# A shared expert moved from the expert blocks into the attention stage of a fused transformer layer

## What was changed

- The shared expert is computed in the first stage, for group t-8: two products of 512 columns give its two hidden parts transposed (`ps_sa`, `ps_sb`, in the bank of `ps_kv`); silu is z * 0.5 * (1 + tanh(z / 2)), with tanh on ScalarE and two passes on VectorE; then four products with w2s into `ps_z`; VectorE adds x1.
- A queue row grows from 132 to 260 words: x1, x1 plus the shared part, scores and number. The scatter stands one step later in GpSimd's order and waits for the sum as well.
- The blocks do the two routed experts alone, and add to the second half of the row. `ps_hT` and `ps_o` have two banks each in turn.
- ScalarE, not VectorE, copies the transposed x1 out of PSUM (`x1T`). The two `keep_warm` calls of each step of the first stage go. Some phases stand elsewhere in the engines' orders, and some semaphores are shared.

```diff
+ROW = 2 * D + 4
 # VectorE, first stage
-                if gate:
-                    gate_input(h, rh)
+                if late:
+                    gate_slots(t - 8, (r - 8) % RING)
+                    shared_hidden(t - 8)
                 if soft:
                     scores(g)
...
+            def shared_hidden(h):
+                dve.wait_ge(s_sht, done(h, 1))
+                dve.scalar_tensor_tensor(sh_u[:], sh_t[:], 1.0, ps_sa, ALU.add, ALU.mult).then_inc(s_shu, 1)
+                dve.wait_ge(s_shu, done(h, 1))
+                dve.scalar_tensor_tensor(sh_hT[:].rearrange("p g d -> p (g d)"), sh_u[:], 0.5, ps_sb,
+                                         ALU.mult, ALU.mult).then_inc(s_shid, 1)
+            def shared_sum(h, rh):
+                dve.wait_ge(s_shout, done(h, 1))
+                dve.tensor_tensor(x1g[:, rh, :, D:2 * D], ps_z[:], x1g[:, rh, :, 0:D], ALU.add).then_inc(s_mix, 1)
 # ScalarE, first stage
                     act.activation(gz[:, rg % 2], ps_z[:], ACT.Gelu).then_inc(s_gz, 1)
+                g = t - 8
+                if runs(g, 1):
+                    act.wait_ge(s_shmm, done(g, 1))
+                    act.activation(sh_t[:], ps_sa, ACT.Tanh, scale=0.5).then_inc(s_sht, 1)
+                if runs(t - 5, 1):
                     act.preload_act_table_set(EXP_LN)
+                g, rg = t - 7, (r - 7) % RING
+                if runs(g, 1):
+                    act.wait_ge(s_x1t, done(g, 1))
+                    wait(act, s_logit, done(g - 2, 1))
+                    act.activation(x1T[:, rg % 2], ps_t0[:], ACT.Identity).then_inc(s_x1T, 1)
 # TensorE, first stage
-                    keep_warm(2, ps_t1)
...
+                g, rg = t - 8, (r - 8) % RING
+                if runs(g, 1):
+                    pe.wait_ge(s_x1T, done(g, 1))
+                    wait(pe, s_kv, done(t - 2))
+                    wait(pe, s_shid, done(g - 1, 1))
+                    turned = x1T[:, rg % 2].rearrange("p g d -> p (g d)")
+                    pe.matmul(ps_sa, wall[:, E, 0], turned, start=True, stop=True)
+                    pe.matmul(ps_sb, wall[:, E, 1], turned, start=True, stop=True).then_inc(s_shmm, 1)
+                # then the projection with wo that gelu waits for
...
                     wait(pe, s_kv, done(g - 1))
+                    wait(pe, s_shid, done(t - 8, 1))
                     # then the key and value products into ps_kv
...
+                g = t - 8
+                if runs(g, 1):
+                    pe.wait_ge(s_shid, done(g, 1))
+                    pe.wait_ge(s_gz, done(t - 5, 1))
+                    for i in range(G):
+                        mm = pe.matmul(ps_z[:, i], sh_hT[:, i], wall[:, E, 2], start=True, stop=True, skip_group_check=True)
+                    mm.then_inc(s_shout, 1)
 # the blocks, TensorE
-                    pe.matmul(ps_ha[q][:, 0:2], xsT[:, q], wall[:, E, 0:2], start=True, stop=True, skip_group_check=True)
-                    pe.matmul(ps_ha[q][:, 2:4], xsT[:, q], up(ea), start=True, stop=True, skip_group_check=True)
-                    pe.matmul(ps_hb[q][:, 0:2], xsT[:, q], up(eb), start=True, stop=True).then_inc(s_hmm, 1)
+                    pe.matmul(ps_h[q][:, 0:2], xsT[:, q], up(ea), start=True, stop=True, skip_group_check=True)
+                    pe.matmul(ps_h[q][:, 2:4], xsT[:, q], up(eb), start=True, stop=True, skip_group_check=True).then_inc(s_hmm, 1)
...
-                    wait(pe, s_o, upto(b - 1))
-                    pe.matmul(ps_o, hidT[:, q, 0], wall[:, E, 2], start=True, stop=False)
-                    pe.matmul(ps_o, hidT[:, q, 1], down(ea), start=False, stop=False)
-                    pe.matmul(ps_o, hidT[:, q, 2], down(eb), start=False, stop=True).then_inc(s_omm, 1)
+                    wait(pe, s_o, upto(b - 2))
+                    pe.matmul(ps_o[q], hidT[:, q, 0], down(ea), start=True, stop=False)
+                    pe.matmul(ps_o[q], hidT[:, q, 1], down(eb), start=False, stop=True).then_inc(s_omm, 1)
...
-                    wait(pe, s_hidT, upto(b - 1))
-                    for k in range(3):
-                        mm = pe.transpose(ps_hT[:, k], hid[:, rb % 2, k], ident)
+                    wait(pe, s_hidT, upto(b - 2))
+                    for k in range(TOPK):
+                        mm = pe.transpose(ps_hT[rb % 2][:, k], hid[:, rb % 2, k], ident)
 # the blocks, ScalarE and VectorE: one silu and one product fewer a block
```

More of the change, by code:

```diff
@@ L39 @@
 CAP = 72 * P
-NULL = PAIRS * CAP
+NULL = PAIRS * CAP - BS
 BLOCKS = NB * T // BS + PAIRS
-ROW = D + 4
-SCORE, WHERE = D, D + 2
+ROW = 2 * D + 4
+SCORE, WHERE = 2 * D, 2 * D + 2
 NOWHERE = 1 << 20
@@ L200, in build @@
         hpos = sb("hpos", [P, G, PAIRS])
-        slot = sb("slot", [P, 2, G], U32)
+        slot = sb("slot", [P, RING, G], U32)
+        sh_t = sb("sh_t", [P, G * P])
+        sh_u = sb("sh_u", [P, G * P])
+        sh_hT = sb("sh_hT", [P, G, P])
         ps_kv = psum("ps_kv", [P, G, 2, D])
@@ L210, in build @@
         ps_s_flat = ps_s_bank[:].rearrange("p g d -> p (g d)")
+        ps_sa = ps_kv[:, 0:2].rearrange("p g k d -> p (g k d)")
+        ps_sb = ps_kv[:, 2:4].rearrange("p g k d -> p (g k d)")
         ps_logit = ps_t0[:, 0, 0:G * E].rearrange("p (g e) -> p g e", g=G)
@@ L217, in build @@
         s_const = sem("s_const")
-        s_bpart, s_init = sem("s_bpart"), sem("s_init")
+        s_init = sem("s_init")
         s_xin = sems("s_xin", RING)
@@ L226, in build @@
         s_prod, s_sc, s_max, s_dif, s_exp = (sem("s_" + n) for n in ("prod", "sc", "max", "dif", "exp"))
-        s_msk = sem("s_msk")
         s_den, s_rden, s_prob, s_pv = (sem("s_" + n) for n in ("den", "rden", "prob", "pv"))
@@ L237, in build @@
         s_meta = sem("s_meta")
+        s_shmm, s_sht, s_shu, s_shid, s_shout, s_mix = (sem("s_" + n) for n in ("shmm", "sht", "shu", "shid", "shout", "mix"))
         s_queue = sems("s_queue", RING)
@@ L244, in build @@
         xsT = sb("xsT", [P, 2, P])
-        silu = sb("silu", [P, 2, 3, D])
-        hid = sb("hid", [P, 2, 3, D])
-        hidT = sb("hidT", [P, 2, 3, P])
+        silu = sb("silu", [P, 2, TOPK, D])
+        hid = sb("hid", [P, 2, TOPK, D])
+        hidT = sb("hidT", [P, 2, TOPK, P])
         o_st = sb("o_st", [P, RING3, 6])
@@ L267, in build @@
         ps_x = (ps_t0, ps_t1)
[L268 to L271, removed]
+        ps_h = [ps_kv[:, 2 * q:2 * q + 2].rearrange("p g k d -> p (g k) d") for q in range(2)]
+        ps_hT = (ps_z, ps_s_bank)
+        ps_o = (ps_q[:, 0], ps_y[:, 0])
         s_wx = sem("s_wx")
         s_count, s_tab, s_plan, s_planned = sem("s_count"), sem("s_tab"), sem("s_plan"), sem("s_planned")
-        s_padding, s_null = sem("s_padding"), sem("s_null")
+        s_padding = sem("s_padding")
         s_pad = sems("s_pad", PAIRS)
@@ L296, in steps, with pipeline @@
                 body(t, t % ring)
-        def pipeline(eng, body, last, lo=2 * RING + 1):
+        def pipeline(eng, body, last, lo=2 * RING + 2):
             steps(eng, body, RING, lo, NG - 1 + lo % RING, last)
@@ L353, in done @@
             return min(g, NG - 1) + 1 - first if isinstance(g, int) else g + (1 - first)
-        TABLE, PLAN = 1, 13
+        TABLE, PLAN = 8, 13
         HUB = NG - 1 + 6 + 1
@@ L416, in _ @@
             sp.wait_ge(s_padding, 2)
-            sp.dma_start(queue_dram[NULL:NULL + BS, :], pad[:]).then_inc(s_null, 16)
+            sp.dma_start(queue_dram[NULL:NULL + BS, :], pad[:]).then_inc(s_edge, 16)
             sp.wait_ge(s_tab, TABLE)
@@ L420, in _ @@
                 fill(sp, j)
-            sp.wait_ge(s_null, 16)
+            sp.wait_ge(s_edge, 80)
             for i in range(RING):
@@ L446, in _ @@
             pool.memset(kv[:, 0:2], 0.0).then_inc(s_init, 1)
-            pool.memset(x1g[:, :, :, D:ROW], 0.0).then_inc(s_init, 1)
+            pool.memset(x1g[:, :, :, SCORE:ROW], 0.0).then_inc(s_init, 1)
             pool.memset(xT[:, RING - 1], 0.0).then_inc(s_init, 1)
@@ L464, in scatter @@
                 pool.wait_ge(s_meta, done(g, 1))
+                pool.wait_ge(s_mix, done(g, 1))
                 for i in range(G):
-                    pool.indirect_dma_start(queue_dram, bass.IndirectOffsetOnAxis(ap=slot[:, rg % 2, i:i + 1], axis=0),
+                    pool.indirect_dma_start(queue_dram, bass.IndirectOffsetOnAxis(ap=slot[:, rg, i:i + 1], axis=0),
                                             x1g[:, rg, i], None).then_inc(s_queue[rg], 16)
@@ L489, in body @@
                     pool.tensor_tensor(r3[:, rg % 2], gz[:, rg % 2], xres[:, rg], ALU.add).then_inc(s_r3, 1)
-                scatter(t - 8, (r - 8) % RING)
-            pipeline(pool, body, NG + 8)
+                scatter(t - 9, (r - 9) % RING)
+            pipeline(pool, body, NG + 9)
             def body(t, r):
@@ L506, in body @@
                         pool.indirect_dma_start(out_rows, bass.IndirectOffsetOnAxis(ap=xs[:, k, WHERE:WHERE + 1].bitcast(U32), axis=0),
```

(107 more changed lines are left out.)

3 lines of the change are left out of this document (removed).

## The program it belongs to

```python
x = layernorm(x + attention(x))            # windows of 3 tokens, 16 heads, gelu at the end
scores, sel = top_k(softmax(x @ gate_w.T), 2)          # 2 of 8 experts for each token
routed = score * x
for each token and each of its two experts e:
    out_routed += (silu(routed @ w1[e]) * (routed @ w3[e])) @ w2[e]
shared = (silu(x @ w1s) * (x @ w3s)) @ w2s             # every token
x = layernorm(x + shared + out_routed)
```

## Where the time went without the edit

| | before |
|---|---|
| time, median of 3 runs | 523.24 us (522.55 to 523.57) |
| the profiled execution: its time, its span | 524.44 us, 522.6 us |
| PE, DVE, ACT, POOL busy | 458.9, 365.2, 335.1, 255.0 us |
| mean granted TensorE clock | 0.948 of full speed |

### Its profile

How to read it: one execution, slowest core, us unless ns; L and a number is a source line. 1 busy time by engine, 2 the same in 40 slices (tenths; PEclk the granted TensorE clock), 3 DMA queues, 4 the chain that set the end, 5 groups by cost and what they waited for, 6 DMA issues and landing times.

```text
span 522.6 us, 12465 instructions
## 1 busy us (share of the span) xinstructions
PE 458.9 (88%) x3042; PEld 384.7 (74%) x3043; DVE 365.2 (70%) x1649; ACT 335.1 (64%) x881; POOL 255.0 (49%) x261
## 2 busy tenths in 40 slices
PE   3778999999999999687478999999999999999940
PEld 0446777888888888565336998998998998999930
DVE  4475687999999998955642667677677677676650
ACT  0445589999999998668314565565665665656620
POOL 1022253376766767564740354554554554554552
PEclk9998999999999999797569999999999999999985
DMA  6221011122221111000122223122121121111000
GB/s 212 110 79 41 21 40 42 42 63 66 85 65 61 46 47 47 22 21 22 48 89 64 71 80 75 47 53 55 43 63 41 46 59 44 56 50 46 14 0 1
DMA packets 27907, 28.46 MB, mean 54 GB/s; under 512 B 5402, under 2 KB 21542, under 8 KB 27738
## 3 DMA queue, kind: packets, MB, share of 16 engines
q1 hardware_dynamic: 21866, 18.96, 12.9%
q0 software_dynamic: 4992, 8.54, 4.9%
q10 hardware_dynamic: 1008, 0.47, 0.3%
HBM read 17.47 MB, written 12.31 MB: 57 GB/s over the span
## 4 chain that ended last, share of the span: by engine, by line
PE 53%; ACT 19%; DVE 9%; issue 9%; POOL 4%; DMA 3%; SPq 1%; POOLq 0%; ACTq 0%; DVEq 0%
PE ps_kv L1169 8%; PE ps_kv L1170 7%; PE ps_z L1191 6%; PE ps_s L1185 4%; PE ps_s L1184 4%; PE ps_s L1183 4%; PE ps_q L1171 4%; PE ps_y L1171 4%; ACT xh L917 3%; DVE sc L565 3%; ACT x1g L927 3%; ACT yh L962 3%; POOL pv L477 2%; PE ps_kv L1120 2%; PE ps_t L1176 2%
## 5 line engine op out<-in xcount | busy, mean ns | idle before, releaser
L506 POOL DMA_INDIRECT out<-xs x92 | 91.7, 997 | 76.8 <-DVE xs L861 55.2
L477 POOL TENSOR_TENSOR pv<-kv,prob 128x512 f32<-128x512 f32 x51 | 53.5, 1077 | 86.6 <-DVE prob L682 86.6
L995 ACT ACTIVATE xsT<-ps_t 128x128 f32<-128x128 f32 x92 | 25.6, 278 | 97.9 <-PE ps_t L1176 97.9
L466 POOL DMA_INDIRECT queue_dram<-x1g,slot x64 | 62.9, 982 | 20.2 <-issue 16.5
L835 DVE TENSOR_TENSOR xs<-xs,ps_s 128x128 f32<-128x128 f32 x92 | 26.6, 289 | 63.8 <-PE ps_s L1185 62.9
L1169 PE MATMUL ps_kv<-wall,xsT 128*128 128x256 f32 x184 | 55.8, 385 | 1.4 <-ACT xsT L995 0.9
L1170 PE MATMUL ps_kv<-wall,xsT 128*128 x184 | 54.7, 379 | 0.0
L501 POOL TENSOR_TENSOR o_rs<-o_ve,minus_half 128x4 f32<-128x4 f32 x23 | 24.0, 1043 | 50.2 <-DVE o_ve L855 50.2
L1008 ACT ACTIVATE hidT<-ps_z 128x384 f32<-128x384 f32 x92 | 45.2, 492 | 4.6 <-PE ps_z L1191 1.6
L1191 PE MATMUL ps_z<-packed,hid 128*128 128x128 f32 x276 | 45.2, 273 | 0.0
L1170 PEld LDWEIGHTS ps_kv<-wall,xsT 128*128 128x128 f32 x184 | 34.9, 190 | 4.8
(11 more groups left out here) (157 smaller groups left out, 1220.4 us busy)
## 6 DMA issues: line engine op xcount, KB each, us to landing
x_both<-in_L_attn_input_feature SPq DMA_DIRECT2D x31, 256.0 KB, 2.8
xs<-queue_dram SPq DMA_DIRECT2D x92, 66.0 KB, 1.8
wall<-in_experts SPq DMA_DIRECT2D x1, 1728.0 KB, 11.1
out<-xs POOLq DMA_INDIRECT x92, 2.3
queue_dram<-pad SPq DMA_DIRECT2D x22, 66.0 KB, 1.6
queue_dram<-x1g,slot POOLq DMA_INDIRECT x64
packed<-in_packed SPq DMA_DIRECT2D x1, 674.5 KB, 4.0
queue_dram<-pad ACTq DMA_DIRECT2D x7, 66.0 KB, 2.0
```

What stands on the lines that cost most here:

```text
L466: pool.indirect_dma_start(queue_dram, bass.IndirectOffsetOnAxis(ap=slot[:, rg % 2, i:i + 1], axis=0), x1g[:, rg, i], None).then_inc(s_queu ...
L477: ins = pool.tensor_tensor(pv[:, j].rearrange("p g (h d) -> p g h d", h=HEADS), kv[:, G * rg + j:G * rg + j + G, 1].rearrange("p g (h d) - ...
L506: pool.indirect_dma_start(out_rows, bass.IndirectOffsetOnAxis(ap=xs[:, k, WHERE:WHERE + 1].bitcast(U32), axis=0), xs[:, k, 0:D], None, bou ...
```

## On the chip

Change in run time: +2.7%.

| | before | after |
|---|---|---|
| time, median (lowest to highest) | 523.40 us, 4 runs (522.55 to 526.67) | 538.13 us, 4 runs (535.99 to 541.16) |
| profiled execution: time, span | 524.44, 522.6 us | 541.16, 539.3 us |
| first gelu, last gelu | 68.61, 246.29 us | 69.95, 284.33 us |
| first fetch of a block | 273.60 us | 322.69 us |
| first fetch to the end | 249.0 us | 216.6 us |

The ratio is 1.0274, 95% interval 1.0198 to 1.0349: slower, since the whole interval lies above 1, and inside the predicted range. The profiled execution is the longest of the four, so that its spans differ by 16.7 us where the medians differ by 14.7. By its own times the first stage takes 49.1 us longer up to the first fetch, and the blocks 32.4 us less.

The account below looks back on a forecast made before the run. TensorE was taken to pace the blocks before and GpSimd's loop after, with no engine having room in the first stage. 523 less 33 for the blocks plus 36 for the first stage gave 526 us, range 504 to 545.

Parts of the forecast that it names:

- The likeliest case: Whole kernel: 526 us, from 523 less 33 for the blocks plus 36 for the first stage.
- the term of the first stage: First stage, sixteen groups of shared work: 36 us added, 21 on nine full steps and 15 on seven draining steps.
- I put 2.3 us on the nine full steps, 21 us.: First stage, full steps: about 1.3 us of added work per engine a group, plus stalls, 2.3 us a step.
- 1.3 us of plain work for VectorE and for ScalarE: First stage, each group: VectorE three passes for one handed over, ScalarE a tanh and that copy; about 1.3 us each.
- the 78.8 us that I read as full: First stage before: TensorE shows 78.8 us of work in 80, read as no engine having room.
- the bank as a stall: First stage: the key and value product waits until VectorE has emptied the same bank; within 2.3 us a step.
- I put 15 us there: First stage, seven draining steps: the added shared chain and tanh's table switches, 1.28 us each, cost 15 us.
- The chain I named: First stage, draining steps: product, tanh, two VectorE passes, product and sum run in turn; within the 15 us.
- The blocks give back ... about 33 us: The 92 blocks: 23 batches of four each gain 1.45 us, about 33 us, and GpSimd becomes the limit.
- GpSimd's loop of power, normalisation and scatters: Blocks: each of the three waits for another, about 8.15 us per four blocks, 2.04 us a block.
- 15/22 of 2.41: Blocks: without the shared expert's 7 of 22 passes TensorE needs 1.64 us a block, worth 70 us over 92 blocks.
- The strongest way to end not slower: Whole kernel: stalls hide and the first stage pays only 1.3 us for sixteen groups, 21 us, giving 511 us.

## Looking back

### Why the prediction was right or wrong

**The main cause.** The kernel became 14.7 us slower since the shared expert costs the first stage more than it gives back in the blocks: up to the first fetch of a block the profile shows 49.1 us more, from there on 32.4 us less. Two pieces make most of the loss. One is the shared work itself, 23.2 us from the first gelu to the first fetch; with that work left out of the first stage, and the wait with it, the kernel took 499.32 us. The other, 14.7 us, is one wait. The shared products lie in the PSUM bank of the key and value products, so that TensorE can't go on until VectorE has read them; that closes a loop of TensorE, gelu, tanh and two VectorE passes, 15.40 us a step where a step took 12.04. With all the work kept, but the two passes reading SBUF, so that this wait ended at the tanh, the step was 13.73 us and the kernel 523.82 us, level with before (ratio 1.0004, 0.9978 to 1.003). So the shared work uses up what the blocks give back, and the wait makes the difference to before.

**The sum, 523 - 33 + 36 = 526 us (the kernel before, less the gain of the blocks, plus the loss of the first stage), range 504 to 545.** The range held 538.13, and the direction was right, with some luck: the sum lay only 3 us above the kernel before, and slower had a chance of 0.51. The likeliest case was 12 us too low, and all of that lies in the term of the first stage: 36 predicted, 49.1 measured (29.6 in the nine full steps of the pipeline, 17.6 in the seven steps in which it drains, 1.9 ahead of them).

**"I put 2.3 us on the nine full steps, 21 us."** Mis-sized. The nine steps took 29.6 us more (137.6 us from gelu to gelu against 108.0), 3.3 us each. I took 1.3 us of plain work for VectorE and for ScalarE and about 1 us of stalls. The plain work sets the step through TensorE, whose part I had not priced: the shared products take it 2.9 us a step, and the fillers that went had taken 1.2 (8.3 of the 78.8 us that I read as full). With the wait ended early its products stand back to back at 13.73 us, 1.7 us over the old step, which is that difference. The wait adds 1.67 us. I had named the bank as a stall, but put on it a size and not the length of its loop. In the trace of the kernel after the loop is 11.93 us from the key and value products to gelu (10.91 before) and 3.48 from gelu through tanh and the two passes back to the products. Whether that length could have been added up ahead, from the rows of before, was not tried.

**"I put 15 us there"** (the draining steps): 17.6 us in the profile. The chain I named is there: product, tanh, two passes, product, sum. The granted clock doesn't explain the longer drain: its mean there was 0.73 before, with fillers, and 0.85 after. Tanh switches tables less than I thought: no load stands between gelu and tanh, and where no gelu is left three loads of 1.28 us appear in one step (291.48, 293.87 and 295.67 us), not two in each. The Trainium skill (ScalarE: Activation LUTs, section "Table sets: the hidden batching unit") names tanh in the sets of exp and of sigmoid, and its row for the set of gelu doesn't name it. This trace shows it beside gelu: gelu at 150.81, tanh at 151.31, and the next load only at 151.91 us.

**"The blocks give back ... about 33 us".** The size was right, 32.4 us. The reason, that GpSimd's loop of power, normalisation and scatters becomes the limit in place of TensorE's 1.64 us, was half of it. GpSimd's loop was read rightly, 8.15 us for four blocks forecast and 7.96 to 7.98 measured. But with that loop cut, so that the normalisation no longer waited for the power, the kernel stayed at 536.19 us. TensorE doesn't reach 1.64 us a block in this kernel: it needs 1.88 for most blocks, 2.13 where a word of the plan is loaded and about 2.7 twice in sixteen, a mean of 2.01. With the experts fixed, so that it loads no plan and works out no addresses, GpSimd's 7.96 us a batch showed alone, 535.86 us; with both away TensorE did run at 1.64 us a block, and the kernel took 512.09 us. The step that failed is the price of TensorE's block as 15/22 of 2.41: the passes shrink so, the instructions between them don't. In the kernel before, most blocks with the same loads and addresses took 2.40 to 2.41 us, and one in sixteen 2.8; that the queued products covered these instructions there is my reading, no run shows it. That the forecast of 33 us held is in part luck: TensorE's own 2.01 us happens to lie beside GpSimd's 1.99.

**"The strongest way to end not slower", 511 us** with stalls hidden and 21 us paid. The stalls didn't hide; even with the wait ended early the kernel only drew level with before, at 523.82 us.

What stays open: how the 0.24 to 1.1 us that a block takes beyond its products split between the load from the plan and the working out of addresses. The branch of the loop over sixteen blocks is a small part: it stays when the experts are fixed, and with the power freed as well the two blocks at the turn took 1.69 and 1.68 us against 1.64. The 9.9 us that the first stage lost without the shared work were not split among wide rows, order, the copy on ScalarE and missing fillers.

### What to carry to other kernels

Work that is moved into a stage where several engines are nearly full should be priced in two ways: as plain work on every engine, TensorE included and without its fillers, and as a loop. For the loop, add up the path from a buffer's first write through every engine that must read it and back to the next write, in each engine's fixed order, and compare that sum with the step. Here a bank shared with later products cost 14.3 us (538.13 against 523.82) that no busy time showed. Where a stage gets faster, look for all limits just above the new pace: here two stood at 2.0 us a block, and taking away either alone brought about 2 us, which the noise covers, both together 26.

### What was not expected of the hardware

- TensorE's own instructions between its products (the load from the plan, the addresses of the experts) hardly showed at 2.41 us a block, where it was busy 99.86 of 100 us. At 1.64 us of products most blocks took 0.24 us more, and two in sixteen about 1.1 us more. With constant addresses, and the wait for GpSimd's power away, that went: 1.64 us a block, busy 80.00 of 80 us.
- From 120 to 200 us the first stage ran at a granted clock of 1.00, 2.4 GHz, with TensorE busy 71.7 of 80 us and no fillers, as it had at 78.8 with them. In the drain, with TensorE busy 43.1 of 62.5 us before and 60.8 of 80.2 us after, it was at 1.2 GHz for parts of the time in both kernels, mean 0.73 and 0.85.
- An indirect scatter costs GpSimd 1.28 us (0.98 and 0.30 until the next), the same for a batch before and after; four of them, 4.9 us, a power of 1.07 and 0.85 us ahead of the first scatter make 6.8 us a batch, which is what most batches took (6.80 to 6.84) with the experts fixed and the wait for the power away.
